# Shared small tiles of 64 rows for two experts instead of 32 rows for four, turned one unit later, and a ring of three chunks for rows read early

**Profile.** How to read it: one execution, slowest core, us unless ns; L and a number is a source line. 1 busy time by engine, 2 the same in 40 slices (tenths; PEclk the granted TensorE clock), 3 DMA queues, 4 the chain that set the end, 5 groups by cost and what they waited for, 6 DMA issues and landing times.

```text
span 1017.3 us, 12319 instructions
## 1 busy us (share of the span) xinstructions
PE 883.6 (87%) x3830; PEld 523.5 (51%) x3830; DVE 478.0 (47%) x1171; ACT 207.8 (20%) x513; POOL 472.3 (46%) x457
## 2 busy tenths in 40 slices
PE   6999989989995886988898988989899998967298
PEld 2434534544444354645665756666666665644043
DVE  4787767787685233312223232323232223355468
ACT  2032231232112011112222222222222221211000
POOL 0410056066256672565565556664566664452200
PEclk9999999999995987989999999999999998989589
DMA  9950030120030546456678766886767987977595
GB/s 342 336 156 21 1 96 4 42 79 21 1 109 2 167 118 212 149 207 220 223 260 286 276 232 224 320 300 221 246 252 259 333 301 288 341 242 277 197 414 227
DMA packets 77530, 203.53 MB, mean 200 GB/s; under 512 B 21350, under 2 KB 21734, under 8 KB 77080
## 3 DMA queue, kind: packets, MB, share of 16 engines
q1 hardware_dynamic: 48984, 131.31, 35.9%
q0 software_dynamic: 28480, 71.42, 20.9%
HBM read 165.30 MB, written 50.18 MB: 212 GB/s over the span
## 4 chain that ended last, share of the span: by engine, by line
PE 59%; another core or an unknown queue 9%; issue 9%; DVE 7%; DMA 6%; ACT 2%; SPq 1%; POOL 0%; DVEq 0%; POOLq 0%; ACTq 0%
PE bank L2066 18%; PE bank L2088 8%; PE bank L1839 7%; PE bank L1886 5%; PE bank L2056 5%; PE bank L2201 4%; PE bank L2079 3%; PE bank L2098 2%; PE bank L1850 2%; DMA spare<-y_rows 2%; DMA qcos<-y_rows 2%; DMA y_rows<-kcos,sid_group 1%; PE bank L1971 1%; PE bank L1912 1%
## 5 line engine op out<-in xcount | busy, mean ns | idle before, releaser
L2066 PE MATMUL bank<-h2T,store 128*128 128x256 f32 x1024 | 246.5, 397 | 0.0
L762 POOL DMA_INDIRECT slot_table<-pair,place x128 | 131.4, 1027 | 180.2 <-DVE place L1280 117.0
L2066 PEld LDWEIGHTS bank<-h2T,store 128*128 128x128 f32 x1024 | 199.7, 200 | 27.6
L819 POOL DMA_INDIRECT store<-h_rows,gid_fixed x128 | 133.6, 1044 | 57.1 <-issue 40.4
L2088 PE MATMUL bank<-store 128*128 128x512 f32 x256 | 131.9, 638 | 18.6 <-DVE ksin L1656 14.9
L1052 ACT ACTIVATE h2T<-bank 128x512 f32<-128x512 f32 x151 | 84.6, 596 | 165.4 <-PE bank L2056 94.4
L1626 DVE TENSOR_TENSOR store<-bank,store 128x256 f32<-128x256 f32 x64 | 27.1, 424 | 192.9 <-ACT store L1062 142.2
L1839 PE MATMUL bank<-store 128*128 128x512 f32 x256 | 113.8, 595 | 0.0
L834 POOL DMA_INDIRECT y_rows<-kcos,tbl x66 | 69.0, 1045 | 85.0 <-DVE kcos L1656 45.9
L2056 PEld LDWEIGHTS bank<-const,store 128*128 128x128 f32 x604 | 70.8, 143 | 67.5 <-issue 61.8
L834 POOL DMA_INDIRECT y_rows<-ksin,tbl x62 | 65.7, 1059 | 76.5 <-DVE ksin L1656 30.8
(11 more groups left out here) (303 smaller groups left out, 853.3 us busy)
## 6 DMA issues: line engine op xcount, KB each, us to landing
store<-in_experts SPq DMA_DIRECT2D x65, 768.0 KB, 9.2
store<-y_rows SPq DMA_DIRECT2D x16, 768.0 KB, 9.4
store<-in_experts SPq DMA_DIRECT2D x14, 512.0 KB
store<-in_w_mod SPq DMA_DIRECT2D x5, 1024.0 KB, 10.6
x<-in_x SPq DMA_DIRECT2D x4, 1024.0 KB, 11.2
h_rows<-h SPq DMA_DIRECT2D x4, 1024.0 KB
bias_kv<-y_rows SPq DMA_DIRECT2D x16, 256.0 KB
out_dram<-x SPq DMA_DIRECT2D x16, 256.0 KB, 6.4
```

Of the source, the lines that this page charges most:

```text
L762: pool.indirect_dma_start(out=slots[:, :], out_offset=bass.IndirectOffsetOnAxis(ap=place[b % 2][:, i, k:k + 1], axis=0), in_=pair[:, b * T ...
L819: pool.indirect_dma_start(out=xg[s], out_offset=None, in_=h2_rows[:, :], in_offset=bass.IndirectOffsetOnAxis(ap=of, axis=0), bounds_check= ...
L2066: mm = pe.matmul(pair_bank[u % 2][:, j * PAIR:(j + 1) * PAIR], w[:, at:at + INNER], xT[u % 2][:, k, :], start=(k == 0), stop=(k == KC - 1))
```

**Timings so far.**

| what | value |
|---|---|
| median of 3 runs | 1011.76 us (1011.27 to 1021.38) |
| the profiled execution's own time | 1019.4 us |
| its span in the trace | 1017.3 us |
| PE (TensorE) busy | 883.6 us, 87% |
| DVE (VectorE) busy | 478.0 us, 47% |
| POOL (GpSimd) busy | 472.3 us, 46% |
| mean granted TensorE clock | 0.943 |
| memory traffic | 203.53 MB, mean 200 GB/s |

**Computes.**

```
logits = x @ gate_w.T
topv, topi = top_k(logits, 8)
W = zeros(N, 64); W[arange(N), topi] = softmax(topv)
gu = einsum('nh,eih->nei', x, gu_w)          # 64 experts, 2 x 128 wide
inter = silu(gu[..., :128]) * gu[..., 128:] * W[:, :, None]
out = einsum('nei,ehi->nh', inter, dp_w)
out = out + sigmoid(x @ sh_gate1_w.T) * shared_expert(x)
```

**Modification.** Group tiles now hold 64 rows of two experts (32 tiles instead of 16), and there are 3 rest tiles instead of 7, for rows beyond 320 of an expert. The body so has 163 tiles instead of 151, of them 35 small instead of 23. A small tile's inner product is turned after the gate and up product of the next unit, not before it, and its down product comes one unit later; VectorE takes its result one unit later too. The ring of rows read early has three chunks instead of two, the added chunk lying in the two rest weight slots, so that the ring of final read-backs has 7 places instead of 8. An early chunk is added 5 tiles after the place of its read instead of 2, and the experts after which early rows are read move up.

```
-GROUP = 4
+GROUP = 2
-GROUP_AFTER = [7, 9] + [GROUP * (i + 1) for i in range(2, GROUPS)]
-REST_AFTER = [18, 22, 26, 30, 34, 38, 42]
+GROUP_AFTER = [7 + i if i < 6 else GROUP * (i + 1) for i in range(GROUPS)]
+REST_AFTER = [17, 25, 33]
-SOON = 2
-EARLY_UPTO = [44, 52, 56, 60, 60]
+SOON = 5
+EARLY_UPTO = [42, 50, 56, 58, 60]
-ECHUNKS = 2
+ECHUNKS = 3
-BACK = 8
+BACK = 7
...
-                   + [spare[:, :]])
+                   + [spare[:, :]] + [w[:, i * D:(i + 1) * D] for w in rest_w for i in range(3)])
...
             def taken(u):
-                if u:
-                    for n in UNIT[u - 1]:
+                for b in [u - 2] * (u - 2 in SINGLE_UNIT) + [u - 1] * (1 <= u <= UNITS and u - 1 not in SINGLE_UNIT):
+                    for n in UNIT[b]:
                         take_y(n)
...
             def downs(u):
-                if u in SINGLE_UNIT:
-                    down_single(u)
-                else:
-                    down(u, slot_of(u))
+                if u - 2 in SINGLE_UNIT:
+                    down_single(u - 2)
+                if 1 <= u <= UNITS and u - 1 not in SINGLE_UNIT:
+                    down(u - 1, slot_of(u - 1))
...
                 if u + 1 < UNITS:
                     turn(u + 1)
-                if u - 1 in SINGLE_UNIT:
-                    turn_inter(u - 1)
...
                     gate_up(u, slot_of(u))
-                if u:
-                    downs(u - 1)
+                if u - 1 in SINGLE_UNIT:
+                    turn_inter(u - 1)
+                downs(u)
             turn_inter(UNITS - 1)
-            downs(UNITS - 1)
+            downs(UNITS)
+            downs(UNITS + 1)
```

More of the change, by code:

```diff
@@ L157 @@
 ID_AT = 14
+IDS_UNIT = next(u for u in range(UNITS) if UNIT[u][0] >= ID_AT + REST + 5)
 PART_OF_EXPERT = {e: i for i, (a, b) in enumerate(PARTS) for e in range(a, b)}
@@ L701, in _ @@
                             load_fixed(next_in_slot(e))
-                    if i == FIRST_SLOTS // GROUP:
+                    if i == (FIRST_SLOTS - 1) // GROUP:
                         sp.wait_ge(s_addr, 2)
@@ L1697, in _ @@
                 gated(u)
-                if UNIT[u][0] == ID_AT + REST + 5:
+                if u == IDS_UNIT:
                     list_rest()
@@ L1705, in _ @@
             taken(UNITS)
+            taken(UNITS + 1)
             while added < CHUNK * ADDED:
```

**Outcome.** Run time went up by 3.5%.

The changed kernel takes 1047.2 us, median of 10 runs (1044.49 to 1050.63), against 1015.86 us of the kernel before in the same comparison. The ratio is 1.0352 with a 95% interval of 1.0317 to 1.0387: it is 3.5% slower, where 999 us were forecast. The ratio compares fast runs alone, and the kernel before has several slow ones; the medians of all runs are 3.1% apart. The profiled execution has a span of 1045.9 us, 28.6 us more than before. Of these, 5.0 us lie ahead of the 17th expert's gate and up product (529.4 us against 524.4 us), 32.2 us between the 17th and the 49th (305.6 us against 273.4 us), and behind that the changed kernel is 8.6 us shorter (211.0 us against 219.6 us). So the loss sits in the middle of the body.

A forecast was written before the change was run, and what follows sets the result against it. TensorE was taken to set the pace in the expert body. Added tiles less removed waits and a fuller clock, 47 - 33 - 14 - 5 - 8 = -13 us, gave 999 us, between 980 and 1018.

The forecast's parts named there:

- The twelve small tiles cost 47 us of TensorE: Expert body: twelve added small tiles cost about 50 us of TensorE, some 47 with the overlap of neighbours.
- all of the work lies on the path: Expert body: all of the twelve added tiles' TensorE work, some 47 us, was taken to lengthen the kernel.
- the four dropped rest tiles' weight loads: Rest tiles: the dropped weight loads were counted as nothing.
- The later turn takes away 33 of the 35.3 us: Small tile's turn: with gate and up products ahead of it, about 33 of 35.3 us of wait for VectorE go.
- The ring and the end: 14 + 5 + 8 us: Later adds save 14 of 18.6 us before down products; smaller gaps lose 5; full clock near the end gives 8.
- The smaller gaps: TensorE's smaller waits in the expert body, 9.5 and 7.7 us, should lose about 5 us.
- the shorter read-back ring: Final sums: the shorter final ring was counted as nothing.
- The way to the other side: Near the end: reads and scatters still hold VectorE, only 25 us of waits go, 1034 us; slower by over 1%: 0.17.

**Why the prediction was wrong.**

The main cause of the miss is the later turn (a small tile's inner product turned behind the next unit's gate and up product, its down product one unit later), on the new tiles. It was forecast as the largest gain, 33 us, and is a loss of 22 us by the medians, 28 us by the ratios: with the order of before put back, and all else changed, the kernel is within 0.7% of the kernel before (1024.83 us, ratio 1.0071), and with it 3.5% slower (1047.2 us). The twelve added tiles, about 36 us beside the new ring (the moved early experts included), use up the 28.9 us that the ring brings, so that nothing is left to pay for it.

- **The twelve small tiles cost 47 us of TensorE.** Right in sign and kind, too high in size. TensorE's busy time from 380 us on rose from 544.63 to 575.95 us, by 31.3 us. Alone the tile plan cost 28.8 us (1045.95 us), 2.4 us a tile where 47 / 12 = 3.9 were forecast. The step that all of the work lies on the path was too strong: with the tile plan alone TensorE was busy 34.9 us more and idle 10.1 us less. The net also holds whatever the four dropped rest tiles' weight loads gave, which was not tried by itself.
- **The later turn takes away 33 of the 35.3 us that TensorE waits ahead of it.** This is the step that failed. It took a wait that is moved behind 3.6 us of other work for covered, since the turn itself takes 0.3 us and VectorE's copy 0.3 us. Three things were overlooked. First, the waits move and do not go away. In the kernel before with the later turn alone, the wait ahead of the turn fell from 35.3 to 8.1 us, but the waits ahead of the fixed tiles' down product, the turning of rows and the fixed tiles' gate and up product rose by 28.6 us together; over TensorE's products of the expert units 74.2 us of wait became 72.4 us, and the kernel took 8.2 us longer (beside the new ring, 8.8 us). Second, part of the 35.3 us would have gone without the turn: 12.3 us of them lie behind the 49th expert's start, where VectorE is held by early reads, and the ring alone brought these to 3.2 us. Third, the later turn has its own wait: in the changed kernel VectorE got word of a turn that ended at 573.82 us only at 578.79 us, and TensorE, with 4 us of work between, stood 1.45 us before the down product. Its wait there went from 3.1 to 17.3 us, and ahead of the small tile's gate and up product from 7.7 to 13.6 us.
- **Why it is worse with the new tiles.** With the later turn and the old tiles, the signal was 3.4 to 5.2 us late after tiles of two 64-row parts and 0.015 us or less after tiles of four 32-row parts, in turns. The change makes every small tile a two-part tile. Issuing the same product in four parts, with nothing else altered, gave back 12.7 us by the medians and 23 us by the ratios (1034.54 us), and the signals that came over 0.5 us late went from 20 of 29 to 2 of 30. Between the starts of the 17th and the 49th expert, where the changed kernel lost most, TensorE's idle time went from 30.5 to 12.8 us, with 11.7 us in the order of before. So the waits that the order adds there go with the two-part product. The rest, about 7 us there, is mostly busy time and is not taken apart.
- **The ring and the end: 14 + 5 + 8 us.** Right in kind, and in size partly by luck. The ring of early rows alone gave 28.9 us (988.21 us) against the 27 summed from these terms, by the profile all of it behind the 49th expert's start. There the wait ahead of the fixed tiles' down product fell by 16.6 us (14 were forecast), and TensorE's busy time fell by 10.5 us at a higher granted clock, 0.94 and not 0.88 (8 were forecast). The smaller gaps gave none of their 5 us there, and the shorter read-back ring, counted as nothing, cost 15.2 - 11.5 = 3.7 us of wait at the final sums. The 9.1 us of the turn's wait that the ring took away, and that had been put down to the later turn, helped to make up for these two.

The sum with measured sizes, in per cent of the kernel before: ring -2.8, tiles beside the ring +3.5, later turn beside both +2.8, together +3.5. These are steps along one path, and the last depends on the tiles, as said. The way to the other side that the prediction named (1034 us, reads and scatters that still hold VectorE) is not where the loss came from: behind the 49th expert's start the changed kernel is 8.6 us faster, though one turn there still waits 12.6 us for VectorE behind early reads. The loss lies between the 17th and the 49th expert, 32.2 us.

**What to carry to other kernels.**

A wait that is moved behind other work is gone only if the distance covers the whole path of signal, copy and signal back, and that path has to be read from the trace (end of the producer to start of an idle consumer), not from the instructions' own times. When two remedies act on the same waits, ask which of the waits each would leave if it were alone. And when the shape of a tile and the order around it change together, price them in both combinations; here parts that cost 2.8% and 0.8% and gained 2.8% alone gave a loss of 3.5% together.

**What the runs showed of the hardware.**

TensorE's signal of a finished instruction can come microseconds after its end while TensorE keeps running. In the changed kernel the turn's signals around 573 to 856 us are mostly 4.0 to 5.4 us late, and ScalarE and VectorE, idle, start together when they come: at 578.76 to 578.85 us the semaphores of a gate and up product (ended 573.71), of the turn (573.82) and of a turning of rows (574.26) rise within 0.1 us of each other. TensorE had then been idle for 1.0 us. It does not need to be idle, though: in the kernel before, the turn that ended at 577.09 us was signalled at 579.46 us with TensorE busy throughout. Other engines' signals in the same microseconds came within 0.03 us.

The Trainium skill, "TensorE: Matmul & The Clock Gate", section "The cost: per-tile semaphore tail", gives for small products packed into the array, each of which raises a semaphore, a tail of about 25 ns + 4.7 ns for each tile + 26.3 ns for each increment. By it the signal of one turn would be about 56 ns (an estimate from that page, one tile and one increment). The prompt signals here, 0.014 us after the recorded end, are no longer than that; the 5.0 us ones are far longer, and the measurement decides.

What makes the signal late stays open. Under the later turn it goes with the small product's two parts (16 records of TensorE in 1.95 us) as against four (32 records in 1.93 us). The parts are not the whole of it: two of nine signals after 32-row tiles were late as well, and with the new tiles in the order of before 12 of 28 recorded signals came over 0.5 us late (up to 5.5 us), at a smaller price: 9.9 us of wait ahead of the small tile's products, where the changed kernel has 30.9. The gap behind the turn does not decide it: with the later turn alone and the old tiles, the signal was 5.06 us late where the next instruction started 0.28 us after the turn (574.84 to 575.12 us), and prompt where it started 0.25 us after it (592.83 to 593.08 us).
